# Wave stage of an audio tower: quarter turns moved from VectorE to GpSimd, one wave in four folded, four index buffers

## The chip, the cores and the metric

The kernel runs on all 8 cores of one Trainium2 chip. Each core computes one of 8 batch elements, with the same program and the same weights, and no core talks to another. The time of a run is that of its slowest core, in microseconds of the device. The profile is one execution on the slowest core of that execution.

## The reference

The program is a tower of nine layers on a hidden state of 128 channels by 367 frames (a convolution, then four pairs of a mixing layer and a feed-forward layer). The change is in the sixth of the eight layers behind the convolution, called the wave stage here. It computes sums of sines and cosines of scaled channels, looked up at 1024 steps of a full turn:

```python
def _lookup_sin_cos(theta):
    sin_t, cos_t = _lut_tables()
    idx = jnp.mod(jnp.round(theta * (LUT_SIZE / TWO_PI)), LUT_SIZE).astype(jnp.int32)
    return (sin_t[idx], cos_t[idx])
wavelength = 1.0 + jnp.abs(W)
theta = x[..., None, :] / wavelength + B_param
sin_theta, cos_theta = _lookup_sin_cos(theta)
cos_sum = jnp.sum(cos_theta * attn_cos, axis=-1)
sin_sum = jnp.sum(sin_theta * attn_sin, axis=-1)
out = jnp.einsum('bsn,dn->bsd', cos_sum, proj_cos_w) + jnp.einsum('bsn,dn->bsd', sin_sum, proj_sin_w)
return jax.nn.silu(out)
```

`x` is the layer-normed state, `W`, `B_param`, `attn_cos` and `attn_sin` are 64 waves by 128 channels. So each core needs 64 x 128 x 367 sines and as many cosines.

## The kernel before

The stages follow each other, each in a block of its own in which the five engines run their own lists of instructions and meet only at semaphores. Channels lie on the 128 partitions and frames along them (368 with one column of padding). Between blocks GpSimd clears the semaphores of the stage that ended.

The wave stage, `wave_ffn`, works through its 64 waves in 16 batches of four. A batch goes through five steps:

- VectorE, `make_indices` (L2014): four phase products, one for each wave, `normed` times a per-partition column of scales plus a column of offsets, written as integers into an index buffer `wave_idx`. These are rounded steps of a turn.
- VectorE, `add_quarter` (L2020): for some of the waves the index plus 256, a quarter turn, into further rows of the same buffer. The sine of this is the cosine of the wave. Before the change these are two of the four waves.
- VectorE, `sign_index` (L2025): a shift left and a shift right in one instruction over all rows of the buffer, which leaves the index within half a turn to either side.
- ScalarE: the direct sine over all rows of the index buffer (L1972); for the other waves, the folded ones, the absolute value of the index (L1975), and then the sine of a quarter turn minus that (L1978, with a bias column), which is their cosine. All go to a buffer `wave_wav`, of which there are two.
- TensorE (L1955): 16 products of the sines and cosines with the weights `wave_pick`, added up in one bank over all batches. It runs when the last sine of a batch is there.

The order on each engine is the order of the code. VectorE does products, quarter turn and shift of one batch after the other and is held back only by the number of index buffers: the products of a batch wait until ScalarE has taken the absolute values (`fold_ready`) of the batch that used the buffer before. Each further step waits for the one ahead of it (`phase_ready`, `quarter_ready`, `index_ready`). GpSimd has no work in this stage before the change. After the last batch ScalarE copies the sums, TensorE multiplies them with the projection, ScalarE takes the silu and VectorE adds it to the state.

Of the kernel before, what the change touches and what calls it, by code (L numbers as in the profile page):

```python
# [15 lines left out]
ALU = mybir.AluOpType  # L16
# [41 lines left out]
def wait_from(eng, sem, value):  # L58

    if value > 0:  # L60
        eng.wait_ge(sem, value)
# [299 lines left out]
def keep_clock(nc, g, products):  # L361


    for _ in range(products):
        nc.tensor.matmul(g.ps[:, SPARE_BANK, 0:DIM], g.ident[:, :], g.centre[:, :], start=True, stop=True)  # L365
# [1535 lines left out]
def wave_ffn(nc, g):  # L1901

    waves, steps = 64, 1024
    to_steps = steps / (2.0 * np.pi)
    step_angle = 2.0 * np.pi / steps
    rows, pair = 32, 2
    halves, batches = waves // rows, rows // pair
    four, folded = halves * pair, 2
    direct = four - folded
    EVEN = FRAMES + 1  # L1910
    SUM_BANK, OUT_BANK = 0, 1
    IDX_RING, FOLD_RING, WAV_RING = 3, 2, 2
    unused_bits = 32 - steps.bit_length() + 1
    COS, SIN = 0, 1
    w = g.wave
# [1 line left out]
    with ExitStack() as ctx:  # L1917
# [4 lines left out]
        idx = [s.sb(f"idx{p}", [DIM, four + direct, EVEN], I32) for p in range(IDX_RING)]  # L1922
# [8 lines left out]
        block = ctx.enter_context(nc.Block())  # L1931

        def wave_of(m, b):

            half, i = divmod(m, pair)
            return half * rows + b * pair + i

        def place_of(part, m):

            if part == SIN:  # L1940
                return m
            return four + (m - folded if m >= folded else direct + m)

        @block.tensor
        def _(pe):
            norm.tensor(pe)
            pe.wait_ge(prep, 1)
            for b in range(batches):
                pe.wait_ge(wave_ready, b + 1)
                for i in range(pair):  # L1950
                    for part in range(2):
                        for half in range(halves):
                            m = half * pair + i
                            group, n = part * halves + half, wave_of(m, b)
                            ins = nc.tensor.matmul(g.ps[group * rows:(group + 1) * rows, SUM_BANK, 0:FRAMES],  # L1955
                                                   g.wave_pick[:, part, n * rows:(n + 1) * rows],
                                                   wav[b % WAV_RING][:, place_of(part, m), 0:FRAMES],
                                                   start=(b == 0 and i == 0), stop=(b == batches - 1 and i == pair - 1))
                ins.then_inc(used, 1)
            pe.wait_ge(copied, 1)  # L1960
            nc.tensor.matmul(g.ps[:, OUT_BANK, 0:FRAMES], w.proj[:, :], sums[:, :], start=True, stop=True
                             ).then_inc(projected, 1)
            keep_clock(nc, g, AT_END)

        @block.scalar
        def _(act):
# [17 lines left out]
            act.wait_ge(projected, 1)  # L1984
            nc.scalar.activation(out[:, :], g.ps[:, OUT_BANK, 0:FRAMES], ACT.Silu).then_inc(silu, 1)

        @block.vector
        def _(dve):
            done = Steps(dve, step)
            nc.vector.memset(half_pi[:, :], float(np.float32(np.pi / 2)))  # L1990
            dve.wait_ge(w.loaded, w.loads)

            done(nc.vector.scalar_tensor_tensor(w_t[:, :], w.w_t[:, :], -1.0, w.w_t[:, :], ALU.mult, ALU.max))
            done(nc.vector.tensor_scalar(w_t[:, :], w_t[:, :], 1.0, None, ALU.add))
            done(nc.vector.reciprocal(w_t[:, :], w_t[:, :]))
            done(nc.vector.tensor_scalar(w_t[:, :], w_t[:, :], to_steps, None, ALU.mult))
            nc.vector.tensor_scalar(b_t[:, :], w.b_t[:, :], to_steps, None, ALU.mult)

            for part, a in ((COS, w.a_cos), (SIN, w.a_sin)):
                for half in range(halves):  # L2000
                    at = half * rows * rows
                    ins = nc.vector.tensor_copy(g.wave_pick[:, part, at:at + rows * rows:rows + 1],
                                                a[:, half * rows:(half + 1) * rows])
            ins.then_inc(prep, 1)
            norm.vector(dve)
            dve.wait_ge(prep, 1)
            dve.wait_ge(norm.ready, 1)

            def make_indices(b):

                wait_from(dve, fold_ready, b - IDX_RING + 1)
                for m in range(four):
                    n = wave_of(m, b)
                    ins = nc.vector.tensor_scalar(idx[b % IDX_RING][:, m, :], g.normed[:, 0:EVEN], w_t[:, n:n + 1], b_t[:, n:n + 1],  # L2014
                                                  ALU.mult, ALU.add)
                ins.then_inc(phase_ready, 1)

            def add_quarter(b):
                dve.wait_ge(phase_ready, b + 1)
                nc.vector.tensor_scalar(idx[b % IDX_RING][:, four:, :], idx[b % IDX_RING][:, folded:four, :], float(steps // 4),  # L2020
                                        None, ALU.add).then_inc(quarter_ready, 1)

            def sign_index(b):
                dve.wait_ge(quarter_ready, b + 1)
                nc.vector.tensor_scalar(idx[b % IDX_RING][:, :, :], idx[b % IDX_RING][:, :, :], unused_bits, unused_bits,  # L2025
                                        ALU.logical_shift_left, ALU.arith_shift_right).then_inc(index_ready, 1)

            make_indices(0)
            add_quarter(0)
            for b in range(batches):  # L2030
                sign_index(b)
                if b + 1 < batches:
                    make_indices(b + 1)
                    add_quarter(b + 1)
            dve.wait_ge(silu, 1)
            nc.vector.tensor_tensor(g.hidden[:, :], g.hidden[:, :], out[:, :], ALU.add).then_inc(added, 1)
            dve.wait_ge(added, 1)
# [111 lines left out]
def audio_tower(nc, arrays, out):  # L2149
    g = Shared()  # L2150
    g.d, g.out = arrays, out
    with ExitStack() as ctx:
# [120 lines left out]
        top_two(nc, g, "moe1", True)  # L2273
        full_attention(nc, g)
        wave_ffn(nc, g)
        window_attention(nc, g)
        top_two(nc, g, "moe3", False)
# [93 lines left out]
```

## Time and profile before

| what | us |
|---|---|
| median of 3 runs | 659.13 |
| lowest and highest run | 657.47, 661.82 |
| the profiled execution's own time | 663.61 |
| span of its slowest core, core 3 | 661.8 |
| spans of the other cores | 656.4 to 661.7 |

The span runs from the first instruction of a core to its last; the execution's own time has some 2 us around it. In the rows, PE is TensorE, PEld its weight load, DVE is VectorE, ACT is ScalarE and POOL is GpSimd; L1972 is a line of the kernel's code. Times are from the start of the span. A row of the timeline joins equal instructions that follow each other (x4). PEclk is the granted clock of TensorE as a share of 2.4 GHz.

### The profile page before, as it was taken

To read this page: it belongs to the slowest core of one execution; us is meant where nothing else is said; L and a number is where in the kernel's file an instruction comes from. 1 tells how busy PE (TensorE), PEld (TensorE's weight loads), DVE (VectorE), ACT (ScalarE), POOL (GpSimd) and SP (SyncE) were. 2 spreads that over 40 slices of the span, in tenths; PEclk is the share of its full clock that TensorE was granted. 3 is DMA by queue.
4 is the path that set the end of the run, shared out by engine and by line. 5 is a ranking of instruction groups with operands and counts; after the bars stand their busy time and mean duration, and the time that the engine had idled before them with its cause. 6 is when DMAs were issued, how large, how long until landed. Compare 5 with 4: busy or idle time off the path is not lost. (4 is left out here: it accounts for less than half of the span.)

```text
span 661.8 us, 11507 instructions; the slowest of 8 cores (656.4 to 661.8 us)
## 1 busy us (share of the span) xinstructions
PE 552.7 (84%) x4164; PEld 325.0 (49%) x4164; DVE 475.1 (72%) x1024; ACT 311.5 (47%) x730; POOL 256.8 (39%) x288
## 2 busy tenths in 40 slices
PE   6868889899898678995388889999899467787997
PEld 3534444444444446562144446778744311136786
DVE  7657999999999973637999994478462699903312
ACT  4451965745740003416465560444115399964542
POOL 5796899987875610101466660111300000000000
PEclk9978999999999998877588888899778855558999
DMA  6002100000010003800000000000430000000000
GB/s 132 18 10 83 60 13 14 8 19 2 1 25 1 2 2 118 290 0 0 0 1 0 0 1 0 1 1 1 130 127 1 0 1 0 1 0 1 1 1 12
DMA packets 12970, 17.91 MB, mean 27 GB/s; under 512 B 6417, under 2 KB 11506, under 8 KB 12146
## 3 DMA queue, kind: packets, MB, share of 16 engines
q1 hardware_dynamic: 12914, 17.18, 8.7%
q8 instruction: 33, 0.54, 0.3%
q14 instruction: 23, 0.19, 0.1%
HBM read 15.48 MB, written 0.19 MB: 24 GB/s over the span
## 5 line engine op out<-in xcount | busy, mean ns | idle before, releaser
L769 POOL TENSOR_TENSOR phz_driven<-phz_u,phz_drive 128x736 f32<-128x736 f32 x64 | 103.3, 1619 | 27.8 <-PE ps L551 24.9
L566 PE MATMUL ps<-phz_back,ident 64*64 64x184 f32 x1024 | 55.2, 329 | 17.1 <-DVE phz_z L936 16.2
L551 PE MATMUL ps<-phz_driven,ident 64*64 64x184 f32 x1024 | 58.5, 342 | 11.9 <-POOL phz_driven L769 8.3
L891 DVE TENSOR_TENSOR_SCAN ps<-phz_decays,ps 128x200 f32<-128x200 f32 x128 | 66.5, 566 | 2.5
L1300 POOL TENSOR_TENSOR ssm_h<-ssm_u,ssm_b_lane 128x734 f32<-128x734 f32 x32 | 51.7, 1618 | 31.9 <-ACT ssm_b_lane L1280 25.6
L1955 PE MATMUL ps<-wave_wav,wave_pick 128*32 128x367 f32 x256 | 42.8, 819 | 22.5 <-ACT wave_wav L1978 22.5
L906 DVE TENSOR_TENSOR phz_back<-ps,phz_turn 128x736 f32<-128x736 f32 x64 | 59.2, 925 | 2.2
L539 PE MATMUL ps<-normed,phz_v_lanes 128*128 128x367 f32 x128 | 56.9, 532 | 3.2 <-DVE phz_u L886 3.0
L551 PEld LDWEIGHTS ps<-phz_driven,ident 64*64 64x64 f32 x1024 | 35.1, 135 | 47.8 <-POOL phz_driven L769 24.6
L176 ACT ACTIVATE phz_prod<-phz_turn,phz_starts 128x46 f32<-128x46 f32 x224 | 52.2, 326 | 6.5 <-POOL phz_turn L113 6.3
L1233 PE MATMUL ps<-ssm_hc,ident 128*128 128x367 f32 x128 | 55.0, 563 | 0.0
L1374 DVE TENSOR_TENSOR_SCAN ssm_h<-ps,ssm_h 128x734 f32<-128x734 f32 x32 | 53.6, 1676 | 1.6 <-POOL ssm_h L1300 1.1
L566 PEld LDWEIGHTS ps<-phz_back,ident 64*64 64x64 f32 x1024 | 36.0, 134 | 35.3 <-DVE phz_back L906 25.9
L1460 PEld LDWEIGHTS ps<-moe_w,moe_hid 128*128 128x128 f32 x384 | 45.6, 194 | 3.4 <-issue 0.3
L1460 PE MATMUL ps<-moe_w,moe_hid 128*128 128x128 f32 x384 | 45.7, 277 | 0.0
L2060 POOL MEMSET win_mask<- 128x256 f32 x1 | 0.3, 311 | 115.9 <-issue 115.9
L1450 PE MATMUL ps<-normed,moe_w 128*128 128x367 f32 x128 | 43.9, 488 | 0.5 <-DVE normed L420 0.5
L1505 ACT ACTIVATE moe_hid<-ps,moe_b 128x367 f32<-128x367 f32 x64 | 33.6, 564 | 19.9 <-PE ps L1450 19.1
L886 DVE SCALAR_TENSOR_TENSOR phz_u<-ps,phz_vb,phz_k_rep 128x367 f32<-128x367 f32 x64 | 37.8, 591 | 4.4 <-PE ps L539 4.3
L365 PEld LDWEIGHTS ps<-centre,ident 128*128 128x128 f32 x234 | 34.6, 216 | 5.9 <-issue 4.5
L365 PE MATMUL ps<-centre,ident 128*128 128x128 f32 x234 | 37.4, 304 | 0.0
L1955 PEld LDWEIGHTS ps<-wave_wav,wave_pick 128*32 128x32 f32 x256 | 9.6, 159 | 54.6 <-ACT wave_wav L1978 32.3
(442 smaller groups left out, 1022.9 us busy)
## 6 DMA issues: line engine op xcount, KB each, us to landing
moe_w<-in_moe_w SPq DMA_DIRECT2D x4, 2048.0 KB
moe_w<-in_moe_w SPq DMA_DIRECT2D x2, 1024.0 KB, 6.8
phz_drive<-phz_drive SPq DMA_DIRECT2D x16, 92.0 KB, 2.3
phz_wk<-in_wk_w SPq DMA_DIRECT2D x1, 512.0 KB
phz_wq<-in_wq_w SPq DMA_DIRECT2D x1, 512.0 KB
moe_gamma<-in_moe_gamma SPq DMA_DIRECT2D x1, 512.0 KB
moe_b<-in_moe_b SPq DMA_DIRECT2D x1, 512.0 KB
tok_w<-in_tok_kernel SPq DMA_DIRECT2D x1, 256.0 KB, 3.6
```

The source lines that it names most:

```text
L176: ins = self.nc.scalar.activation(self.in_block(self.prod[c], p)[:, :, tile, :], self.in_block(self.turn, p)[:, :, tile, :], ACT.Copy, sca ...
L365: nc.tensor.matmul(g.ps[:, SPARE_BANK, 0:DIM], g.ident[:, :], g.centre[:, :], start=True, stop=True)
L539: nc.tensor.matmul(g.ps[:, v_bank(n), 0:FRAMES], g.v_lanes[h % 2][:, t, :], g.normed[:, 0:FRAMES], start=True, stop=True).then_inc(v_fille ...
L551: ins = nc.tensor.matmul(rows_of_blocks()[to * HALF:(to + 1) * HALF, x, :, :, TERMS:], g.ident[rows, rows], driven[n % 2][rows, :, x * HAL ...
L566: ins = nc.tensor.matmul(out[to * HALF:(to + 1) * HALF, :].rearrange("p (a c) -> p a c", c=SPAN), g.ident[rows, rows], back[n % 2][rows, x ...
L769: nc.gpsimd.tensor_tensor(driven[n % 2][:, :, :, :], u[h % 2][:, :, c * SPAN:(c + 1) * SPAN].unsqueeze(1).broadcast_to(shape), g.drive_tab ...
L891: ins = nc.vector.tensor_tensor_scan(g.ps[:, STATE_BANK, x * SCANNED:(x + 1) * SCANNED], decays[n // SPANS % 2][:, x, :, :, :].rearrange(" ...
L906: tt(back[n % 2][:, :, :, :, :].rearrange("p x k a (m q) -> p x k a m q", q=STRIDE), blocks, turns, ALU.mult).then_inc(turned, 1)
L1233: ins = nc.tensor.matmul(g.ps[:, Y_BANKS[k], 0:FRAMES], g.ident[:, :], hc[st % RING][:, k, :], start=(st == 0), stop=(st == states - 1))
L1374: nc.vector.tensor_tensor_scan(flat, d_a[st % sides], flat, 0.0, ALU.mult, ALU.add).then_inc(scanned, 1)
L1460: ins = nc.tensor.matmul(out, hid[e % 2][:, k, c * DIM:(c + 1) * DIM], w.w2[:, e, k, :], start=(k == 0), stop=(k == inner - 1))
L1955: ins = nc.tensor.matmul(g.ps[group * rows:(group + 1) * rows, SUM_BANK, 0:FRAMES], g.wave_pick[:, part, n * rows:(n + 1) * rows], wav[b % ...
```

## The change

One wave in four is folded instead of two, so three waves get a quarter turn added, over 1104 elements instead of 736, and this addition moves from VectorE to GpSimd. The index buffer has seven rows instead of six, and there are four such buffers instead of three. On VectorE the phase products are made two batches ahead of the sign shift instead of one.

```diff
-    four, folded = halves * pair, 2
+    four, folded = halves * pair, 1
     direct = four - folded
...
-    IDX_RING, FOLD_RING, WAV_RING = 3, 2, 2
+    IDX_RING, FOLD_RING, WAV_RING = 4, 2, 2
...
+        @block.gpsimd
+        def _(pool):
+            for b in range(batches):
+                pool.wait_ge(phase_ready, b + 1)
+                nc.gpsimd.tensor_scalar(idx[b % IDX_RING][:, four:, :], idx[b % IDX_RING][:, folded:four, :], float(steps // 4),
+                                        None, ALU.add).then_inc(quarter_ready, 1)
+
...
-            def add_quarter(b):
-                dve.wait_ge(phase_ready, b + 1)
-                nc.vector.tensor_scalar(idx[b % IDX_RING][:, four:, :], idx[b % IDX_RING][:, folded:four, :], float(steps // 4),
-                                        None, ALU.add).then_inc(quarter_ready, 1)
-
             def sign_index(b):
...
             make_indices(0)
-            add_quarter(0)
+            make_indices(1)
             for b in range(batches):
                 sign_index(b)
-                if b + 1 < batches:
-                    make_indices(b + 1)
-                    add_quarter(b + 1)
+                if b + 2 < batches:
+                    make_indices(b + 2)
```

The order on VectorE at the start of the batches, before (the number in `wave_idx0` is that of the buffer; 128x368 and the like are partitions by elements written):

```order
L2014 TENSOR_SCALAR wave_idx0<-normed,wave_w_t,wave_b_t 128x368 x4
L2020 TENSOR_SCALAR wave_idx0<-wave_idx0 128x736
L2025 TENSOR_SCALAR wave_idx0<-wave_idx0 128x2208
L2014 TENSOR_SCALAR wave_idx1<-normed,wave_w_t,wave_b_t 128x368 x4
L2020 TENSOR_SCALAR wave_idx1<-wave_idx1 128x736
L2025 TENSOR_SCALAR wave_idx1<-wave_idx1 128x2208
L2014 TENSOR_SCALAR wave_idx2<-normed,wave_w_t,wave_b_t 128x368 x4
```

The same place on VectorE after the change, where the products are line L2021 and the shift is line L2027:

```order
L2021 TENSOR_SCALAR wave_idx0<-normed,wave_w_t,wave_b_t 128x368 x4
L2021 TENSOR_SCALAR wave_idx1<-normed,wave_w_t,wave_b_t 128x368 x4
L2027 TENSOR_SCALAR wave_idx0<-wave_idx0 128x2576
L2021 TENSOR_SCALAR wave_idx2<-normed,wave_w_t,wave_b_t 128x368 x4
L2027 TENSOR_SCALAR wave_idx1<-wave_idx1 128x2576
L2021 TENSOR_SCALAR wave_idx3<-normed,wave_w_t,wave_b_t 128x368 x4
L2027 TENSOR_SCALAR wave_idx2<-wave_idx2 128x2576
```

The quarter turn has left VectorE, the first shift stands behind eight products, and each shift now covers 2576 elements and stands behind the products of the next batch.

The order on GpSimd from the attention stage ahead of the wave stage to the window stage behind it, before (the ISA rows clear semaphores):

```order
L1717 MEMSET wave_pick 128x4096
L1665 UNCONDITIONAL_BRANCH
L73 ISA x49
L2058 UNCONDITIONAL_BRANCH
L2060 MEMSET win_mask 128x256
```

The same place on GpSimd after the change:

```order
L1717 MEMSET wave_pick 128x4096
L1665 UNCONDITIONAL_BRANCH
L73 ISA x28
L1987 UNCONDITIONAL_BRANCH
L1991 TENSOR_SCALAR wave_idx<-wave_idx 128x1104 x16
L1917 UNCONDITIONAL_BRANCH
L73 ISA x21
```

The 16 quarter turns stand between the clearing of two stages' semaphores, which before followed each other, 28 of them ahead of the turns and 21 behind.

## Rows read from the trace of the kernel before

**Rows 1.** The page's first line.
```profile
span 661.8 us, 11507 instructions; the slowest of 8 cores (656.4 to 661.8 us)
```

**Rows 2.** Stretch inside the wave stage: engines' busy us (instructions), granted clock, DMA.
```profile
530.00:577.00 47.00, 34.77 (x208) 7.84 (x208) 46.04 (x84) 46.55 (x41) 0.00 (x0) 0.50 0.00 1
```

**Rows 3.** Groups of the wave stage, shapes apart: busy us, mean ns | idle before.
```profile
L1972 ACT ACTIVATE wave_wav<-wave_idx 128x2208 f32<-128x2208 int32 x16 | 32.5, 2029 | 0.0
L2014 DVE TENSOR_SCALAR wave_idx<-normed,wave_w_t,wave_b_t 128x368 int32<-128x368 f32 x64 | 25.8, 466 | 0.1
L2025 DVE TENSOR_SCALAR wave_idx<-wave_idx 128x2208 int32<-128x2208 int32 x16 | 21.0, 1310 | 0.5
L1978 ACT ACTIVATE wave_wav<-wave_fold,wave_half_pi 128x736 f32<-128x736 f32 x16 | 14.5, 908 | 0.5
L1975 ACT ACTIVATE wave_fold<-wave_idx 128x736 f32<-128x736 int32 x16 | 12.8, 800 | 0.0
...
L2020 DVE TENSOR_SCALAR wave_idx<-wave_idx 128x736 int32<-128x736 int32 x16 | 8.7, 544 | 0.5
```

**Rows 4.** Timeline, start of the wave stage: start us, us, engine, line [idle before].
```profile
522.65 1.61 DVE L2014 TENSOR_SCALAR wave_idx<-normed,wave_w_t,wave_b_t 128x368 int32<-128x368 f32 x4
...
524.88 1.31 DVE L2025 TENSOR_SCALAR wave_idx<-wave_idx 128x2208 int32<-128x2208 int32 x1
526.10 1.61 DVE L2014 TENSOR_SCALAR wave_idx<-normed,wave_w_t,wave_b_t 128x368 int32<-128x368 f32 x4
526.26 1.28 ACT L1972 ACT_TABLE_LOAD   x1 [5.49 <-DVE wave_idx L2025]
527.56 2.04 ACT L1972 ACTIVATE wave_wav<-wave_idx 128x2208 f32<-128x2208 int32 x1
...
531.16 2.03 ACT L1972 ACTIVATE wave_wav<-wave_idx 128x2208 f32<-128x2208 int32 x1
```

**Rows 5.** Timeline, end of the wave stage.
```profile
576.59 1.31 DVE L2025 TENSOR_SCALAR wave_idx<-wave_idx 128x2208 int32<-128x2208 int32 x1
...
585.03 2.68 PE L1955 MATMUL ps<-wave_wav,wave_pick 128*32 128x367 f32 x16 [0.90 <-ACT wave_wav L1978]
```

**Rows 6.** Timeline of GpSimd, 470 to 600 us.
```profile
593.63 0.31 POOL L2060 MEMSET win_mask<- 128x256 f32 x1 [115.89 <-issue]
```

**Rows 7.** Groups on GpSimd over the whole span, shapes apart.
```profile
L769 POOL TENSOR_TENSOR phz_driven<-phz_u,phz_drive 128x736 f32<-128x736 f32 x64 | 103.3, 1619 | 27.8 <-PE ps L551 24.9 <-DVE phz_u L886 1.6
...
L112 POOL TENSOR_TENSOR phz_drive<-phz_prod 128x368 f32<-128x368 f32 x8 | 7.8, 970 | 0.3 <-ACT phz_prod L176 0.2
...
L160 POOL TENSOR_SCALAR phz_carry<-phz_turn 128x16 f32<-128x16 f32 x4 | 1.4, 345 | 0.0
...
L986 POOL CAST moe_aff_parts<-moe_aff_t 96x367 bf16<-96x367 f32 x1 | 0.5, 488 | 26.7 <-DVE moe_aff_t L1125 26.7
...
L2064 POOL TENSOR_SCALAR_AFFINE_SELECT win_mask<-win_mask 128x256 f32<-128x256 f32 x1 | 0.4, 398 | 0.1
```

**Rows 8.** Timeline of the scan stage, VectorE and GpSimd.
```profile
309.67 0.43 DVE L993 COPY ssm_bc_parts<-ssm_bc_mid 32x367 bf16<-32x367 bf16 x1
310.07 0.87 POOL L987 TENSOR_TENSOR ssm_bc_rest<-ssm_bc_rows,ssm_bc_parts 96x367 f32<-96x367 f32 x1
...
311.18 0.71 DVE L1339 TENSOR_SCALAR ssm_diff<-ssm_small 128x734 f32<-128x734 f32 x1
...
311.58 1.05 POOL L989 TENSOR_TENSOR ssm_bc_rest<-ssm_bc_rest,ssm_bc_mid 96x367 f32<-96x367 f32 x1
...
317.85 0.92 DVE L1352 TENSOR_TENSOR ssm_u<-ssm_dt,ssm_uc 128x734 f32<-128x734 f32 x1
...
318.86 1.60 POOL L1300 TENSOR_TENSOR ssm_h<-ssm_u,ssm_b_lane 128x734 f32<-128x734 f32 x1 [6.23 <-DVE ssm_u L1352]
318.88 1.69 DVE L993 COPY ssm_bc_parts<-ssm_bc_mid 32x367 bf16<-32x367 bf16 x1
```

**Rows 9.** Line L886 on VectorE: ns min/median/max, first and last start.
```profile
L886 DVE SCALAR_TENSOR_TENSOR phz_u<-ps,phz_vb,phz_k_rep x64: 587/590/600, 25.7 to 215.7; 128x367 f32<-128x367 f32 x64
```

## Prediction

> **What bounds the kernel now.** I read the first line of the page, then the stretches of time, the groups of instructions, the timeline at both ends of the wave stage, and last the rows of GpSimd elsewhere in the program, since the stage before the change has none. The profiled execution spans 661.8 us [rows 1] inside its own 663.61 us. In the middle of the wave stage, 530 to 577 us, ScalarE is busy 46.55 of 47.00 us and VectorE 46.04 [rows 2]. TensorE's 34.77 us are at a granted clock of 0.50, its lower level of 1.2 GHz, and it waits for ScalarE. So two engines are full at once, and ScalarE is the one that sets the end: the first two direct sines start at 527.56 and 531.16 [rows 4], and the last batch's folded sine releases TensorE at 585.03 [rows 5]. That is 57.47 us for 16 batches, 3.59 us each. VectorE comes round in 3.45 us: its sign shifts start at 524.88 for batch 0 and 576.59 for batch 15 [rows 4, 5], 51.71 us over 15, and it is done 7 us before ScalarE. A cheaper VectorE alone would therefore be worth nothing; ScalarE has to get shorter.
>
> **ScalarE, per batch.** The direct sine of 2208 elements takes 2029 ns and the absolute value of 736 takes 800 [rows 3]. Both read integers and have no bias column, so the slope is (2029 - 800) / 1472 = 0.835 ns per element. The folded sine of 736 takes 908, 108 more than the absolute value of the same size, which I put to its bias column. With one wave folded instead of two, 368 elements move from two instructions into one: the direct sine gains 307 ns (2336), the absolute value falls to 493, the folded sine to 601. That is 307 - 307 - 307 = -307 ns per batch, so 3.28 us instead of 3.59, and 16 x 0.307 = **4.9 us** on the path. The other reading of the slope, between the two sines, (2029 - 908) / 1472 = 0.762, gives 16 x 0.280 = 4.5 us. I take the first, because it compares like with like.
>
> **VectorE, per batch.** The quarter turn (544 ns, L2020) goes. The sign shift grows from 2208 to 2576 elements; its slope, from the 544 ns of 736 elements and the 1310 ns of 2208 [rows 3], is 0.520 ns, so it takes 1.50 us. The four phase products stay: 25.8 us over 64 [rows 3], 1.61 us for four. Each instruction starts a little before the one ahead ends (526.10 against 524.88 + 1.31 [rows 4]), so a round is about 3.05 us, shorter than ScalarE's 3.28. From about batch 11 on VectorE's lead has used up the four buffers and its products wait for the absolute value four batches back. Queued behind that wait is the next sign shift, for which ScalarE waits, but with a lead of well over a batch; it costs nothing.
>
> **The start.** Before, the first sign shift ended 3.54 us after the first product began (522.65 to 526.19 [rows 4]): four products, quarter turn, shift. Now eight products and a longer shift stand ahead: 1.61 + 1.61 + 1.50 + 0.02 = 4.74 us, **1.2 us** later, and ScalarE's table load and its first sine move with it (the load, at 526.26, waits for the shift). GpSimd's first quarter turn runs under the second batch's products and needs to be done in 1.61 us. If it took 2.27 us (below), the start would be 0.7 us later again.
>
> **GpSimd's new work** is 16 quarter turns of 1104 elements, one input, integers. No row of before shows one, so I bound it by the nearest rows [rows 7]. With one input, 367 elements take 488 ns and 256 take 398, 0.81 ns per element: 398 + 848 x 0.81 = 1.08 us. The only scalar operation on GpSimd (16 elements, 345 ns) has a higher fixed part, with which it is 345 + 1088 x 0.81 = 1.23. With two inputs, 736 elements take 1619 and 368 take 970, 1.76 ns per element: 2.27 us. I take 1.2 us, from the one-input rows, as the operation has one input. GpSimd's entry into the stage is covered: its last work ended long before (it then idles 115.89 us up to 593.63 [rows 6]) and the first products end 1.61 us after 522.65; only clearing of semaphores is moved ahead of it.
>
> **The port.** What decides is whether the quarter turn finishes in time beside VectorE. In the scan stage a copy on VectorE that had taken 0.43 us took 1.69 when GpSimd's product had begun 0.02 us before it at 318.86, and ended at 320.57, 0.11 after that product [rows 8]. The other way round, GpSimd's L989 began at 311.58 inside VectorE's L1339 (734 elements in 0.71 us, faster than the products' 1.1 ns each), which ended at 311.89, and took 1.05 instead of the 0.87 of L987 of the same size. So these instructions exclude each other for their whole length. The sign shift, at 0.52 ns per element, is of the fast kind; the products, at 1.1 ns per element or more, are not, and L886, which like them reads a per-partition column and one tensor of the buffer memory, takes 587 to 600 ns in all its 64 executions beside GpSimd's work [rows 9].
>
> The Trainium skill says the same in "SBUF — State Buffer", Who interferes with whom: an instruction of VectorE in a two-port mode and one of GpSimd hold a shared pair of ports, the first to issue for its whole length. These rows agree. By that rule alone a quarter turn can never run beside a sign shift.
>
> In a round of VectorE, the shift of batch b starts when the products of batch b+1 end; the quarter turn of batch b+1 is released at that same moment. VectorE starts its next instruction 0.09 us before the last one ends (526.10 against 526.19); GpSimd started 0.09 us after the VectorE instruction that released it (317.85 + 0.92 = 318.77, against 318.86 [rows 8]). So the shift gets the port and GpSimd waits 1.5 us. Then it has the 1.6 us of the next products, in which nothing excludes it: it ends some 0.09 us (read off L989: 0.74 after the release, of which 367 x 1.76 = 0.65 are its elements) plus 1104 x 0.81 = 0.89 us after the shift, at 2.48 us of the round, and the next shift wants it at 3.05. That leaves 0.5 us, and the quarter turn costs nothing on the path. The cover gives out at (3.05 - 1.50 - 0.09 - 0.05) / 1104 = 1.28 ns per element.
>
> **TensorE** needs 2.68 us for a batch's 16 products (from 585.03 [rows 5]) at the low clock; its round of 3.28 still holds them. What follows the last folded sine is unchanged.
>
> **Sum.** -4.9 + 1.2 = -3.7 us: 663.61 becomes 659.9. The median of the runs shown, 659.13, lies 4.5 us below that execution; on it the forecast is **655.4 us**, -0.6%. About 1% is what a measurement of this kernel can tell from no change.
>
> **Rivals.** *A, GpSimd too slow for its gap.* At the two-input 1.76 ns the turn ends at 1.50 + 0.09 + 1.94 = 3.53 us, and the shift waits. Worse, the products for the next turn have long been done, so GpSimd begins that one at once, before the shift's wait is answered, and holds the port another 2.27 us; the shift follows at 5.8 and ends at 7.2, four products at 8.7. Two batches then take 8.7 us, 4.35 each: the first shift ends at 528.1, the last 65.3 later at 593.4, ScalarE needs 3.3 more, so 596.7 against 585.0: **671 us**. If the shift gets in first instead, a round is 3.6 us and the time about 660.5. For it: no one-input arithmetic of this size, and none on integers, is in the trace. Against: the one-input rows give 0.81. It decides from 1.28 ns on.
>
> The Trainium skill speaks against the change here: "GPSIMD Engine Reference", 3.1 Elementwise, gives 1.8 cycles at 1.2 GHz as the best of a tight loop, an estimated 1104 x 1.5 = 1.66 us, beyond the gap, and advises VectorE for such work, while its 4.1 has one-input operations at about line rate. Rows 7 agree with the second; no run here yet shows which holds for integers.
>
> *B, GpSimd gets the port first.* Then each shift waits out a turn: 0.06 + 1.2 + 1.34 + 1.61 = 4.2 us a round, of which the shift's own elements are 2576 x 0.52 = 1.34. The last shift ends about 528.5 + 15 x 4.2 = 591.5, ScalarE at 594.8: **669 us**. It is decided by some 0.2 us between the two starts, which rows 4 and 8 give to VectorE.
>
> *C, the clock.* With less idle time between batches TensorE might come to 2.4 GHz in the stage; the 2.68 us of products behind the last sine would be 1.34, and I give as much again to the products that follow them: 655.4 - 2.7, **653 us**. Against: 0.50 stood through the whole stretch of rows 2, though TensorE worked in every batch.
>
> **How the numbers follow.** Forecast 0.73 (of its terms only GpSimd's has no row of its own kind); A 0.15, of which 0.10 for 671 and 0.05 for 660.5; B 0.07; C 0.05. The forecast's own bounds are -4.9 + 1.2 and -4.5 + 1.9, 655.4 to 656.5, and medians move by some 2 us as the runs before did (657.47 to 661.82): 653 to 659. The range reaches to 652 and 662, which takes in C and the milder A and leaves out 671 and 669, 0.17. Slower by over 1% (665.7) is those 0.17; faster by over 1% (652.5) is the edge of C and of the forecast, 0.05; the rest 0.78.
>
> **What would show it.** Direct sines at 2.34 us, absolute values at 0.49, folded sines at 0.60, a round of 3.28 us, with ScalarE not idle between batches; the first sine about 6.1 us after the first product instead of 4.9. Sign shifts of 1.50 us, none longer. Quarter turns that the profile shows at about 2.5 us (from their release, through the shift) but of 1.2 us for the first, undisturbed one. Sign shifts of 2.5 us or more, or ScalarE idle before its sines, would mean A or B and a prediction on the wrong side; a granted clock above 0.50 in the stage, C.

## The result and the profile after

The changed kernel takes **674.34 us** (median of 5 runs; 669.76 the lowest) against 659.13 for the kernel before, run beside it. The ratio is **1.021, 95% interval 1.015 to 1.027**: 2.1% slower, where 0.6% faster was forecast.

The page's first line answers to [rows 1].

```profile
span 680.0 us, 11507 instructions; the slowest of 8 cores (665.5 to 680.0 us)
```

Some executions of either kernel take longer, with a lower granted clock on some of their cores: the ratios leave such executions out, and in the profiled one cores 0 and 1 are such (680.0 and 676.6 us), so the rows below are of core 3, with a span of 665.5 us and a mean granted clock of 0.902.

First the stretch in the middle of the wave stage, which answers to [rows 2]: engines' busy us (instructions) for TensorE, its weight loads, VectorE, ScalarE and GpSimd, then the granted clock.

```profile
525.00:585.00 60.00, 34.93 (x212) 7.71 (x208) 57.10 (x62) 43.68 (x40) 56.47 (x13) 0.50 0.00 1
```

ScalarE was full before; now it is busy 43.68 of 60 us. VectorE shows 57.10 and GpSimd 56.47, both as good as full. The clock is 0.50 as before. The groups of the stage, which answer to [rows 3], say what fills them (busy us, mean ns | idle before, and what ended it):

```profile
L1991 POOL TENSOR_SCALAR wave_idx<-wave_idx 128x1104 int32<-128x1104 int32 x16 | 67.9, 4248 | 51.0 <-DVE wave_idx L2021 51.0
L2021 DVE TENSOR_SCALAR wave_idx<-normed,wave_w_t,wave_b_t 128x368 int32<-128x368 f32 x64 | 49.8, 839 | 0.1
...
L1972 ACT ACTIVATE wave_wav<-wave_idx 128x2576 f32<-128x2576 int32 x16 | 37.6, 2350 | 16.9 <-DVE wave_idx L2027 16.9
L2027 DVE TENSOR_SCALAR wave_idx<-wave_idx 128x2576 int32<-128x2576 int32 x16 | 24.6, 1541 | 4.1 <-POOL wave_idx L1991 4.1
L1978 ACT ACTIVATE wave_wav<-wave_fold,wave_half_pi 128x368 f32<-128x368 f32 x16 | 9.6, 602 | 0.5
...
L1975 ACT ACTIVATE wave_fold<-wave_idx 128x368 f32<-128x368 int32 x16 | 7.9, 493 | 0.0
```

ScalarE's instructions are as forecast: 2350, 493 and 602 ns, 3.45 us in all. But it now idles 16.9 us ahead of its sines, and VectorE's shift ends that wait. On VectorE the shift has its 1.5 us; the **phase products**, which the change doesn't touch, went from 466 to 839 ns each, 25.8 to 49.8 us in all. GpSimd's turn takes 4248 ns, its wait behind the shift included. Now the timeline from the start of the stage, which answers to [rows 4], and one round of it:

```profile
510.10 3.93 DVE L2021 TENSOR_SCALAR wave_idx<-normed,wave_w_t,wave_b_t 128x368 int32<-128x368 f32 x8
511.81 6.90 POOL L1991 TENSOR_SCALAR wave_idx<-wave_idx 128x1104 int32<-128x1104 int32 x2 [45.79 <-DVE wave_idx L2021]
515.19 2.40 DVE L2027 TENSOR_SCALAR wave_idx<-wave_idx 128x2576 int32<-128x2576 int32 x1 [1.16 <-POOL wave_idx L1991]
...
518.96 2.35 ACT L1972 ACTIVATE wave_wav<-wave_idx 128x2576 f32<-128x2576 int32 x1
...
524.64 1.48 DVE L2027 TENSOR_SCALAR wave_idx<-wave_idx 128x2576 int32<-128x2576 int32 x1
524.80 4.37 POOL L1991 TENSOR_SCALAR wave_idx<-wave_idx 128x1104 int32<-128x1104 int32 x1 [0.29 <-DVE wave_idx L2021]
...
526.04 3.33 DVE L2021 TENSOR_SCALAR wave_idx<-normed,wave_w_t,wave_b_t 128x368 int32<-128x368 f32 x4
...
529.30 1.48 DVE L2027 TENSOR_SCALAR wave_idx<-wave_idx 128x2576 int32<-128x2576 int32 x1
```

The turns of the first two batches took 6.90 us for the two, and the first shift waited 1.16 us for the first of them [<-POOL L1991] and then took 2.40 us itself. The first sine starts 8.86 us after the first product (518.96 - 510.10), 4.91 before. In the round from 524.64 VectorE waits for no semaphore at all: shift and products stand end to end, 1.48 + 3.33 us less an overlap, and the next shift starts at 529.30. That is **4.66 us a round**, against ScalarE's 3.59 before. The four products of this round, by themselves (ns min/median/max, first and last start):

```profile
L2021 DVE TENSOR_SCALAR wave_idx<-normed,wave_w_t,wave_b_t x4: 459/853/1405, 526.0 to 528.0; 128x368 int32<-128x368 f32 x4
```

Two take 459 and 461 ns, as in [rows 3]. The first takes 1245, the fourth 1405. The turn beside them runs from 524.80 to 529.17: the first product starts at the end of the shift, and the fourth ends at 529.37, 0.20 after the turn. So VectorE's lost time shows as longer instructions, not as idle time. The shifts themselves (all 16):

```profile
L2027 DVE TENSOR_SCALAR wave_idx<-wave_idx x16: 1481/1482/2396, 515.2 to 585.0; 128x2576 int32<-128x2576 int32 x16
```

They take 1481 to some 1500 ns but for the first, with 2396: the second batch's turn begins just ahead of it. At the end of the stage, which answers to [rows 5], TensorE's last products take the 2.67 us that they took before:

```profile
586.49 2.35 ACT L1972 ACTIVATE wave_wav<-wave_idx 128x2576 f32<-128x2576 int32 x1 [1.01 <-DVE wave_idx L2027]
...
589.93 2.67 PE L1955 MATMUL ps<-wave_wav,wave_pick 128*32 128x367 f32 x16 [1.72 <-ACT wave_wav L1978]
```

From the first product to these last 16 the stage takes 79.83 us (589.93 - 510.10); before, 62.38 (585.03 - 522.65). That is 17.45 us more: 3.95 at the start and 13.5 in the rounds. The span of core 3 is only 3.7 us longer than in the profile of before, because the other stages took less time in this execution: 12.55 us less up to the first product (510.10 against 522.65) and 1.20 less from the last batch's matmuls on, at a mean granted clock of 0.902 against 0.861. Of the 659.13 us of before, 17.45 are 2.6%, which lies inside the interval of the ratio.

### The profile page after: what moved, and what is told of

It is laid out like the page before. It is cut to its first block and busy times, and to the rows that moved or that the text cites. A ratio compares the mean times of both kernels' runs of the same rounds, so it can differ in the third digit from the quotient of the medians.

```text
span 680.0 us, 11507 instructions; the slowest of 8 cores (665.5 to 680.0 us)
## 1 busy us (share of the span) xinstructions
PE 551.4 (81%) x4164; PEld 325.1 (48%) x4164; DVE 493.5 (73%) x1008; ACT 307.8 (45%) x730; POOL 324.6 (48%) x304
## 5 line engine op out<-in xcount | busy, mean ns | idle before, releaser
L1991 POOL TENSOR_SCALAR wave_idx<-wave_idx 128x1104 int32<-128x1104 int32 x16 | 68.0, 4248 | 54.0 <-DVE wave_idx L2021 54.0
L1955 PE MATMUL ps<-wave_wav,wave_pick 128*32 128x367 f32 x256 | 41.1, 789 | 41.3 <-ACT wave_wav L1978 41.3
L2021 DVE TENSOR_SCALAR wave_idx<-normed,wave_w_t,wave_b_t 128x368 int32<-128x368 f32 x64 | 49.8, 839 | 0.1
L1972 ACT ACTIVATE wave_wav<-wave_idx 128x2576 f32<-128x2576 int32 x16 | 37.6, 2350 | 16.9 <-DVE wave_idx L2027 16.9
L886 DVE SCALAR_TENSOR_TENSOR phz_u<-ps,phz_vb,phz_k_rep 128x367 f32<-128x367 f32 x64 | 37.8, 592 | 5.0 <-PE ps L539 4.9
```

The lines of the kernel that those rows point to most:

```text
L1991: nc.gpsimd.tensor_scalar(idx[b % IDX_RING][:, four:, :], idx[b % IDX_RING][:, folded:four, :], float(steps // 4), None, ALU.add).then_inc ...
```

## The experiments

The measure of the stage in this table is the time from the start of the first product to the start of the last matmul of the last batch, over the eight cores. The round is that of the engine that sets it, in the middle of the stage. The ratio is to runs of the kernel before on the same chip. The median is of all executions, and the kernel before had medians of its own beside each set: 659.13 for the changed kernel, 659.59 for e2, e3 and e4, 654.72 for e5, e6 and e7. So across rows only the ratios and the stages compare.

| kernel | stage, us | round, us | median, us | ratio, 95% interval |
|---|---|---|---|---|
| before | 64.2 to 64.3 | 3.59 ScalarE | 659.13 | |
| changed | 81.6 to 81.7 | 4.66 VectorE | 674.34 | 1.021 (1.015 to 1.027) |
| e2_short: turn of 24 elements | 59.5 to 60.3 | 3.27 ScalarE | 654.83 | 0.994 (0.988 to 1.001) |
| e3_on_vector: turn back on VectorE | 64.9 to 65.8 | 3.70 VectorE | 657.55 | 1.002 (0.997 to 1.007) |
| e4_two_folded: two waves folded | 66.4 | 3.58 ScalarE | 661.89 | 1.003 (0.995 to 1.011) |
| e5_two_inputs: turn adds a tensor | 88.2 to 88.4 | 5.18 VectorE | 682.11 | 1.040 (1.033 to 1.047) |
| e7_copy: a copy for the turn | 65.7 to 66.1 | 3.72 VectorE | 656.32 | 1.001 (0.997 to 1.005) |
| e6_short_index | 52.9 to 53.9 | 3.07 VectorE | 641.62 | 0.981 (0.977 to 0.985) |

**e1_prices** is the kernel before with a block behind its last stage that measures single instructions, first alone and then beside each other; 710.81 us with the block.

```diff
+            for r in (3, 2, 1):
+                done(ts(ib[:, 0:r, :], ia[:, 0:r, :], 256.0, None, ALU.add))
...
+            done(ts(fb[:, :, :], fa[:, :, :], 3.0, None, ALU.mult))
+            done(nc.gpsimd.tensor_tensor(ib[:, :, :], ia[:, :, :], ic[:, :, :], ALU.add))
...
+            def product(dst, src):
+                return nc.vector.tensor_scalar(dst, src, cols[:, 0:1], cols[:, 1:2], ALU.mult, ALU.add)
...
+            for n in range(10):
+                ins = product(prods[:, n, :], fa[:, 0, :])
...
+                ins = product(reads[:, n, :], g.ps[:, 0, 0:W])
```

> The kernel before with a stretch added ahead of the final store, on tiles of its own: GpSimd's operations alone, VectorE's alone, and then one GpSimd operation beside a train of VectorE instructions. Its total time says nothing. Theory 1 (the turn itself is slow on GpSimd): the scalar addition over 1104 integers takes 3.3 us with VectorE idle, as the first turn of the changed kernel did (3.34), and about 2.3 and 1.2 for 736 and 368; whether floats are as slow tells if it is the integer or the operation: 3.3 against some 1.2. The addition of two tiles takes 2.3, the copy 1.1. Rival (it is slow only beside VectorE): 1.2 us here. On the products: if they are of the fast kind after all, 368, 736 and 1104 elements take 0.47, 0.66 and 0.85 us (0.52 ns per element); if not, 0.47, 0.85 and 1.23 (1.04). Beside a turn, if it holds the port only while it reads and while it writes, trains of shifts and of products stop twice for about 0.9 us with a free stretch of about 1 us between; if it holds it throughout, once for 3 us; products that read the accumulator banks are not stopped.

The groups of the block (core 2), mean ns of one behind the comma:

```profile
L2171 POOL TENSOR_SCALAR try_ib<-try_ia 128x1104 int32<-128x1104 int32 x1 | 3.0, 3016 | 54.0 <-DVE try_fc L2194 54.0
L2175 POOL TENSOR_SCALAR try_fb<-try_fa 128x1104 f32<-128x1104 f32 x1 | 3.0, 3009 | 0.1
...
L2176 POOL TENSOR_TENSOR try_ib<-try_ia,try_ic 128x1104 int32<-128x1104 int32 x1 | 2.5, 2532 | 0.1
...
L2171 POOL TENSOR_SCALAR try_ib<-try_ia 128x368 int32<-128x368 int32 x1 | 1.1, 1129 | 0.1
...
L2179 POOL CAST try_fb<-try_ia 128x1104 f32<-128x1104 int32 x1 | 1.1, 1104 | 0.1
...
L2198 DVE TENSOR_SCALAR try_prods<-try_fa,try_cols 128x1104 int32<-128x1104 f32 x1 | 0.9, 855 | 0.0
...
L2198 DVE TENSOR_SCALAR try_prods<-try_fa,try_cols 128x736 int32<-128x736 f32 x1 | 0.7, 664 | 0.0
L2198 DVE TENSOR_SCALAR try_prods<-ps,try_cols 128x368 int32<-128x368 f32 x1 | 0.7, 660 | 0.0
```

GpSimd's turn of 1104 integers takes **3016 ns alone**, 368 take 1129: (3016 - 1129) / 736 = **2.56 ns per element**. Of what was tried, neither the type nor the operation matters (3009 for a float product with a constant). Adding a whole tensor is cheaper, 2532; a cast of 1104 takes 1104. On VectorE the product goes from 664 ns for 736 elements to 855 for 1104, a slope of (855 - 664) / 368 = **0.52 ns**, the same as the sign shift's; read from the accumulator bank 368 elements take 660 ns. Then the trains of ten products beside one GpSimd instruction:

```profile
688.18 5.72 DVE L2198 TENSOR_SCALAR try_prods<-try_fa,try_cols 128x368 int32<-128x368 f32 x10
688.23 3.19 POOL L2183 TENSOR_SCALAR try_ib<-try_ia 128x1104 int32<-128x1104 int32 x1 [0.21 <-DVE try_cols L2209]
...
694.07 5.78 DVE L2198 TENSOR_SCALAR try_reads<-ps,try_cols 128x368 int32<-128x368 f32 x10
694.12 3.00 POOL L2183 TENSOR_SCALAR try_ib<-try_ia 128x1104 int32<-128x1104 int32 x1 [2.69 <-DVE try_cols L2215]
...
700.05 2.51 POOL L2185 TENSOR_TENSOR try_fb<-try_fa,try_fc 128x1104 f32<-128x1104 f32 x1 [2.93 <-DVE try_cols L2221]
```

The first five products of the train that begins at 688.18, and the first of the train that begins at 700.01 (ns min/median/max):

```profile
L2198 DVE TENSOR_SCALAR try_prods<-try_fa,try_cols x5: 453/459/1406, 688.2 to 691.5; 128x368 int32<-128x368 f32 x5
```

```profile
L2198 DVE TENSOR_SCALAR try_prods<-try_fa,try_cols x1: 2761/2761/2761, 700.0 to 700.0; 128x368 int32<-128x368 f32 x1
```

Beside the constant's addition the first product took 1354 and the fourth 1406, with 459 and 458 between, the pattern of the changed kernel. Beside the two-tensor addition (700.05 to 702.56) the first product took 2761 and ended 0.21 after it: stopped for the whole length. Products that read the accumulator bank (694.07, ten in 5.78) kept 646 to 659 ns each, and the turn beside them its 3.00.

**e2_short** leaves the order of the changed kernel and shortens each turn to 24 elements, so most of the cosines are wrong.

```diff
-                nc.gpsimd.tensor_scalar(idx[b % IDX_RING][:, four:, :], idx[b % IDX_RING][:, folded:four, :], float(steps // 4),
+                nc.gpsimd.tensor_scalar(idx[b % IDX_RING][:, four, 0:24], idx[b % IDX_RING][:, folded, 0:24], float(steps // 4),
```

> The changed kernel, whose turn on GpSimd covers 24 of the 1104 elements (the other elements are set to zero once, ahead of the batches, so most cosines are wrong). Order, handovers, buffers and fold are those of the changed kernel. Theory 1 (the length of the turn and the port it holds): a round falls back to ScalarE's 3.28 us, and from the first product to the last batch's matmuls it takes about 58.4 us, against 62.4 before and 79.8 after the change; in all 3 to 5 us faster than before. Rival (the handover between two engines, or VectorE's new order, costs by itself): the round stays above 3.6 us and the time at or above that of before.

```profile
L1973 ACT ACTIVATE wave_wav<-wave_idx 128x2576 f32<-128x2576 int32 x16 | 37.4, 2337 | 0.0
...
L2025 DVE TENSOR_SCALAR wave_idx<-normed,wave_w_t,wave_b_t 128x368 int32<-128x368 f32 x64 | 25.7, 464 | 1.6 <-ACT wave_fold L1976 1.5
...
L1979 ACT ACTIVATE wave_wav<-wave_fold,wave_half_pi 128x368 f32<-128x368 f32 x16 | 9.6, 602 | 0.5
...
L1976 ACT ACTIVATE wave_fold<-wave_idx 128x368 f32<-128x368 int32 x16 | 7.9, 492 | 0.0
```

ScalarE has no idle time ahead of its sines, the products are back at 464 ns, and a round is 3.27 us. The stage is 4.2 us shorter than before (60.0 in the middle of the eight cores against 64.2). So everything in the forecast but GpSimd's turn was there, and the length of the turn costs 81.7 - 60.0 = 21.7 us. The whole run can't be told from before (0.994, 0.988 to 1.001). A part of the 4.2 is TensorE's granted clock, which in this run rose to between 0.61 and 0.71 in the middle of the stage, by core; on cores 6 and 7, whose last 16 products took 2.67 us as before, the stage is 3.9 us shorter.

**e3_on_vector** gives the turn of 1104 elements back to VectorE; one wave in four folded and the order of the products stay.

```diff
-        @block.gpsimd
-        def _(pool):
-            for b in range(batches):
-                pool.wait_ge(phase_ready, b + 1)
-                nc.gpsimd.tensor_scalar(...
+            def add_quarter(b):
+                dve.wait_ge(phase_ready, b + 1)
+                nc.vector.tensor_scalar(...
...
+                add_quarter(b)
```

> The changed kernel with the turn back on VectorE, behind the products of the next batch; one wave in four folded, products two ahead and four buffers stay. Theory 1: VectorE sets the round, 1.61 + 0.74 + 1.50 - 0.1 = 3.75 us, about 65 us from the first product to the last matmuls, 2 to 3 us slower than before and some 14 faster than the change. Rival (the reordering or the fold is what costs): near the changed kernel, 75 us or more in the stage.

```profile
L1972 ACT ACTIVATE wave_wav<-wave_idx 128x2576 f32<-128x2576 int32 x16 | 37.6, 2348 | 3.5 <-DVE wave_idx L2020 3.5
...
L2020 DVE TENSOR_SCALAR wave_idx<-wave_idx 128x2576 int32<-128x2576 int32 x16 | 24.0, 1502 | 0.6
L2025 DVE TENSOR_SCALAR wave_idx<-wave_idx 128x1104 int32<-128x1104 int32 x16 | 11.6, 726 | 0.0
```

VectorE adds the 1104 elements in 726 ns, where GpSimd takes 3016. Its round is then 3.70 us and the stage some 1.5 us longer than before; the run can't be told from before (1.002, 0.997 to 1.007), where 2 to 3 us slower were expected. Less folding without GpSimd moves the bound from ScalarE to VectorE and gains nothing.

**e4_two_folded** keeps GpSimd's turn and folds two waves in four as before, so the turn has 736 elements.

```diff
-    four, folded = halves * pair, 1
+    four, folded = halves * pair, 2
```

> The changed kernel with two waves in four folded, as before, so that the turn on GpSimd covers 736 elements. Theory 1: the turn takes 2.3 us alone; after a shift of 1.31 us it needs some 2.0 more and the last product another 0.2, a round of about 3.5 us, just under ScalarE's 3.59, so the stage is bound by ScalarE again, 64 to 65 us from first product to last matmuls with the later start: 1 to 3 us slower than before. Rival (the handover costs, whatever the size): a round near the 4.66 us of the changed kernel, 78 us.

```profile
L1991 POOL TENSOR_SCALAR wave_idx<-wave_idx 128x736 int32<-128x736 int32 x16 | 47.8, 2990 | 53.1 <-DVE wave_idx L2021 53.1
...
L2021 DVE TENSOR_SCALAR wave_idx<-normed,wave_w_t,wave_b_t 128x368 int32<-128x368 f32 x64 | 40.0, 685 | 0.1
...
L1972 ACT ACTIVATE wave_wav<-wave_idx 128x2208 f32<-128x2208 int32 x16 | 32.5, 2033 | 0.0
```

A turn of 736 elements takes 2990 ns with its wait behind the shift, the products 685 on the mean, and VectorE's round is 3.71 us, where 3.5 were expected. That is more than ScalarE's 3.58, but VectorE has a lead, and ScalarE sets most of the stage, as expected: its sines start some 3.59 us apart for eleven rounds and some 3.67 for the last four. The stage is 2.2 us longer than before, 1.8 of them at the start, where the first sine comes 6.70 us after the first product instead of 4.91. The run can't be told from before (1.003, 0.995 to 1.011). The turn slows VectorE at this size too, but here it costs little. From the first product to the start of the last batch's matmuls the stage takes 64.6 us (62.4 before), inside the 64 to 65 expected.

**e5_two_inputs** makes GpSimd's instruction shorter and its hold of the port longer: it adds a tensor of 256s.

```diff
-                nc.gpsimd.tensor_scalar(idx[b % IDX_RING][:, four:, :], idx[b % IDX_RING][:, folded:four, :], float(steps // 4),
-                                        None, ALU.add).then_inc(quarter_ready, 1)
+                nc.gpsimd.tensor_tensor(idx[b % IDX_RING][:, four:, :], idx[b % IDX_RING][:, folded:four, :], quarter[:, :, :],
+                                        ALU.add).then_inc(quarter_ready, 1)
```

> The changed kernel, with its quarter turn on GpSimd written as an addition of two tensors (the second holds 256 everywhere) in place of an addition of a constant. The measurement of single instructions gave 2.53 us for this form on 1104 elements and 3.02 us for the constant, so the turn alone gets 0.5 us shorter. Theory (the port counts): in the same measurement a product beside the two-tensor addition took 2.76 us, so it was stopped from its start to its end, while beside the constant's addition the products were stopped for some 0.9 us at its start and 0.9 at its end. So all of a batch's products should now wait for the end of the turn: a round of 1.41 + 2.7 + 1.4 = 5.5 us where the changed kernel has 4.66, the wave stage some 13 us longer than in the changed kernel (about 95 us from the first product to the last matmul, where the changed kernel has 81.7), and one product of each four at 2.7 us, three at 0.46. Rival (the turn's own length decides): a round of about 4.2 us and a stage of about 74.

One round of its timeline on core 3, and the four products of the round before:

```profile
543.36 1.49 DVE L2030 TENSOR_SCALAR wave_idx<-wave_idx 128x2576 int32<-128x2576 int32 x1
543.52 3.74 POOL L1994 TENSOR_TENSOR wave_idx<-wave_idx,wave_quarter 128x1104 int32<-128x1104 int32 x1 [1.43 <-DVE wave_idx L2024]
...
544.77 3.84 DVE L2024 TENSOR_SCALAR wave_idx<-normed,wave_w_t,wave_b_t 128x368 int32<-128x368 f32 x4
...
548.54 1.49 DVE L2030 TENSOR_SCALAR wave_idx<-wave_idx 128x2576 int32<-128x2576 int32 x1
```

```profile
L2024 DVE TENSOR_SCALAR wave_idx<-normed,wave_w_t,wave_b_t x4: 459/459/2674, 539.6 to 543.0; 128x368 int32<-128x368 f32 x4
```

One product takes 2674 ns, the others some 459: stopped once, for the whole turn. The round is 5.18 us and the stage 6.6 us longer than that of the changed kernel, though the turn alone is 0.5 us shorter. The rival, that the turn's length decides, fell. The expected size, 5.5 a round and 13 us, was too high: it added durations without the 0.08 us by which VectorE's instructions overlap.

**e7_copy** puts a plain copy in place of the addition, so that three cosines in four are sines.

```diff
-                nc.gpsimd.tensor_scalar(idx[b % IDX_RING][:, four:, :], idx[b % IDX_RING][:, folded:four, :], float(steps // 4),
-                                        None, ALU.add).then_inc(quarter_ready, 1)
+                nc.gpsimd.tensor_copy(idx[b % IDX_RING][:, four:, :], idx[b % IDX_RING][:, folded:four, :]).then_inc(quarter_ready, 1)
```

> The changed kernel with a plain copy in place of GpSimd's addition, so three waves in four get a sine where a cosine belongs. The copy of 1104 elements takes 1.10 us by itself, which is about what the prediction had put for the turn (1.2). So this is the prediction with its price made true, and only its other claim is left, that the products aren't excluded. Prediction's view: a round of 3.28 us, set by ScalarE, and the stage 3.7 us shorter than the kernel before (60.5 where that has 64.2). Theory (the products are excluded too): the copy gets the port after the shift, and the first product waits for it 0.9 to 1.1 us: a round of 1.41 + 1.0 + 1.6, between 3.7 and 4.1 us, set by VectorE, and a stage of 67 to 73 us; slower than before even at the price assumed.

```profile
541.70 1.49 DVE L2026 TENSOR_SCALAR wave_idx<-wave_idx 128x2576 int32<-128x2576 int32 x1
...
541.84 2.32 POOL L1991 COPY wave_idx<-wave_idx 128x1104 int32<-128x1104 int32 x1 [1.41 <-DVE wave_idx L2020]
...
543.11 2.39 DVE L2020 TENSOR_SCALAR wave_idx<-normed,wave_w_t,wave_b_t 128x368 int32<-128x368 f32 x4
...
545.42 1.49 DVE L2026 TENSOR_SCALAR wave_idx<-wave_idx 128x2576 int32<-128x2576 int32 x1
```

```profile
L2020 DVE TENSOR_SCALAR wave_idx<-normed,wave_w_t,wave_b_t x4: 457/460/1252, 543.1 to 545.0; 128x368 int32<-128x368 f32 x4
```

The copy is released with the shift, at 541.84, and ends at 544.16, 2.46 us into the round; the prediction had 2.48 for its turn. But the first product, begun at 543.11, ends only 0.20 after the copy: 1252 ns instead of 460. So a round is 3.72 us, VectorE sets it from the fourth round on, and the stage is 1.8 us longer than before instead of 3.7 shorter: the first sine comes 6.70 us after the first product instead of 4.91, and the rounds together gain nothing. The round is at the low end of what was expected, the stage just below it; the run is level with before (1.001, 0.997 to 1.005), where "slower" was expected.

**e6_short_index** goes from the kernel before another way: 16-bit indices, every cosine as a sine of a quarter turn more, and a mask in place of the two shifts; nothing on GpSimd.

```diff
+    four = halves * pair
-        idx = [s.sb(f"idx{p}", [DIM, four + direct, EVEN], I32) for p in range(IDX_RING)]
-        fold = [s.sb(f"fold{p}", [DIM, folded, EVEN]) for p in range(FOLD_RING)]
+        idx = [s.sb(f"idx{p}", [DIM, 2 * four, EVEN], I16) for p in range(IDX_RING)]
...
+                nc.scalar.activation(wav[b % WAV_RING][:, :, :], idx[b % IDX_RING][:, :, :], ACT.Sin,
+                                     scale=step_angle, bias=minus_pi[:, 0:1]).then_inc(wave_ready, 1)
...
-                nc.vector.tensor_scalar(idx[b % IDX_RING][:, :, :], idx[b % IDX_RING][:, :, :], unused_bits, unused_bits,
-                                        ALU.logical_shift_left, ALU.arith_shift_right).then_inc(index_ready, 1)
+                nc.vector.tensor_scalar(idx[b % IDX_RING][:, :, :], idx[b % IDX_RING][:, :, :], steps - 1, None,
+                                        ALU.bitwise_and).then_inc(index_ready, 1)
```

The weights `wave_pick` get the other sign, since an index of 0 to 1023 minus half a turn gives the negative sine.

> A version that might beat both: from the kernel before, with 16-bit indices, all quarter turns on VectorE, the sign shift replaced by a mask (bitwise and with 1023) and a bias of minus pi in one sine over all eight rows of a batch; no absolute value, no folded sine, nothing on GpSimd. ScalarE: 2944 elements at 0.835 ns and 0.3 us fixed, 2.75 us a batch instead of 3.59. If VectorE's passes over 16-bit indices take half the time per element of those over 32-bit ones (0.26 ns): turn 1472 elements 0.44 us, mask 2944 elements 0.83, products 1.6: a round of 2.9 us, so a stage of some 64.2 - 16 x 0.65 = 54 us and a run about 10 us shorter than before. If they take the same 0.52 ns: turn 0.81, mask 1.60, products 1.65: a round of 4.0 us, a stage of about 71, some 7 us slower than before.

```profile
L1970 ACT ACTIVATE wave_wav<-wave_idx,wave_minus_pi 128x2944 f32<-128x2944 int16 x16 | 43.7, 2746 | 3.7 <-DVE wave_idx L2017 3.4 <-PE ps L1953 0.3
...
L2006 DVE TENSOR_SCALAR wave_idx<-normed,wave_w_t,wave_b_t 128x368 int16<-128x368 f32 x64 | 25.8, 466 | 0.1
L2017 DVE TENSOR_SCALAR wave_idx<-wave_idx 128x2944 int16<-128x2944 int16 x16 | 14.8, 927 | 0.5
L2012 DVE TENSOR_SCALAR wave_idx<-wave_idx 128x1472 int16<-128x1472 int16 x16 | 8.7, 544 | 0.5
```

Between turn and mask the slope is (927 - 544) / 1472 = 0.26 ns per element, half that of [rows 3]; turn and mask together cost 1.47 us for 2944 elements, where shift and turn took 1.85 for 2208. A round is 3.07 us (expected 2.9), set by VectorE, with ScalarE's 2.75 close behind; the stage is 11 us shorter and the run **1.9% faster than before** (0.981, 0.977 to 0.985). It beats both kernels. An index of 16 bits holds phases up to 32 turns of 1024 steps to either side, which is its price.

## Why the prediction was wrong

It gave 655.4 us and a range of 652 to 662; the measured 674.34 lies above it, and the time moved the other way. Its steps, in its order:

**ScalarE.** Right. Sines of 2350, 493 and 602 ns against 2336, 493 and 601; without the turn's cost a round of 3.27 us against 3.28, and a stage 3.9 us shorter against 3.7 on the cores whose last products ran as before (e2_short).

**VectorE without GpSimd.** Right: shifts of 1.48 us against 1.50, and in e2_short 1.49 + 1.61 less the overlaps, 2.94 us a round against 3.05. VectorE's wait for a free buffer began at batch 10 there, where about 11 was forecast, and cost nothing, as forecast: ScalarE has no idle time.

**The price of the turn: the first step that failed.** The term was "1.2 us, from the one-input rows, as the operation has one input", with 2.27 as its upper bound. It measured 3.02 us, 2.56 ns per element in place of 0.81, above that bound and twice the 1.28 at which the cover gives out. The one-input rows of [rows 7] were a cast and a selection; the copy and cast of e1_prices, 1.10 us each, are what had been priced. Arithmetic with a constant is another kind, and the only row of it, 16 elements in 345 ns, was too small to show a slope. "I bound it by the nearest rows" was the weak place: that one input is cheaper than two was an assumption, and for an addition on this engine it was the other way round (3016 against 2532 ns).

The Trainium skill's "GPSIMD Engine Reference", 3.1 Elementwise, would have put the turn beyond its gap (an estimated 1.66 us, named ahead of the result) and prefers VectorE for such work. The measured 3.02 us is longer still, and e3_on_vector's 726 ns agrees with the preference.

**The products not "of the fast kind": the second step that failed.** The 1.1 ns per element behind it was the whole duration divided by the elements, 1.61 us for four products by 4 x 368. The slope is 0.52 (e1_prices), that of the shift, on a large fixed part; and the products are stopped by GpSimd like the shift. [rows 9] could not show that: L886 reads the accumulator bank, and in e1_prices products from that bank ran unhindered beside the turn, those from the buffer memory did not.

**"Exclude each other for their whole length": half right.** For two-tensor work, from which [rows 8] had it, yes: 2761 ns for a product in e1_prices, 2674 in e5_two_inputs. The addition of a constant stops VectorE twice, about 0.8 us at its start and 0.95 at its end, with free time between in which two products pass. The Trainium skill's rule in "SBUF — State Buffer", Who interferes with whom, has the port held for the whole length: e5_two_inputs agrees, the changed kernel's two products of 459 and 461 ns inside the turn do not.

**Who gets the port first.** Right: the shift, in every round but the first. The turn then ended about where its price puts it: 4.53 us into the round from 524.64, where 1.50 + 0.09 + 1104 x 2.56 gives 4.42; with the price as assumed (e7_copy) it ended at 2.46 us of the round against 2.48. So rival B did not happen.

**Rival A** had GpSimd too slow, and its 671 us lies nearest to what came. Its condition was met, not its mechanism: VectorE was to wait for the turn at the shift's semaphore, with sign shifts of 2.5 us or more. It does so only for the first shift and the last (4.1 us together); in the rounds it loses 1.7 us inside its products. Rival A's other step, the next turn begun ahead of the waiting shift, came once, at the first shift (2.40 us). The forecast's 1.2 us at the start became 3.95, of which 1.16 is that wait.

**The two errors apart.** In the stage, from the forecast as e2_short made it real: 60.0 us; with the price assumed but the products stopped, 66.0 (e7_copy), **6.0 us more**; with the price as it is, 81.7, **15.7 us more**. The stopped products alone were enough to take the gain away: with the price right, the time is level with before. The price made it slower. What the price alone would have done, with products that nothing stops, no run shows; the turn would still have ended past the 3.05 us at which the next shift wants it.

**The clock** stayed at 0.50 on core 3 (0.50 to 0.59 over the eight cores), as the forecast had it; rival C did not happen. But this step held by luck: in e2_short, where the rounds came as forecast, TensorE was granted 0.61 to 0.71, and on six cores the last 16 products took 1.44 to 1.53 us instead of 2.68, close to the 1.34 of rival C.

What stays open: that the two stops of a constant's addition are its reading and its writing fits the times (one begins with the turn, one ends with it), but no row shows the port itself. Nor is it shown why a train of 20 short shifts (0.21 us each, e1_prices) was stopped only at the turn's start and then kept the turn waiting to 5.19 us, while the products were stopped at its end too.

## What to carry to other kernels

Before moving work to another engine, look for a row of the same operation on that engine at two sizes, and if there is none, measure one: the nearest rows by the number of inputs were off by a factor of 2.5. Whether two instructions exclude each other is best measured side by side, with the operands where they will lie; a duration divided by its elements misled here, as it mixes the fixed part with the slope. And a lost port shows as longer instructions on the engine that loses, here in the products that the change didn't touch, so compare the mean of every group with before, not only the waits; where an engine is full, narrower data (0.26 ns per element instead of 0.52), together with fewer instructions on ScalarE, gave what moving the work did not.

## What the runs showed of the hardware

GpSimd adds a constant to 1104 elements in 3016 ns, a tensor in 2532, and copies or casts them in 1104. VectorE's product with two per-partition columns has the slope of its fast kind, 0.52 ns per element, with a fixed part of some 275 ns (466 - 368 x 0.52); with two constants in their place 368 elements took 352 ns. The same product out of the accumulator bank takes 660 ns alone and 646 to 659 beside GpSimd's addition.
